# PV of both head quads in one PSUM bank, its last chunk between the next half's first angle sets

## The diff under test

The value columns of a half are laid out as (g q) in place of (q g), so that the 32 columns beginning 16 columns later hold the second quad's head. Both quads of a half then accumulate in bank 7, the first quad's heads at partitions 0, 32, 64, 96 and the second's at 16, 48, 80, 112. One copy per half takes the bank out, behind the normalisation at `m == 1` of the next half, and the ten stores of a half are issued together. Chunk 3 of the second quad leaves its place behind chunk 2: its left 256 columns stand behind angle set 2 of the next half, its right 256 behind set 3. In the last half of all it keeps its place. Waits on bank 6 for PV are gone.

```diff
+        v_flat = v_s[:, :, :, :].rearrange("p t h r -> p t (h r)")
-        o_sb = sb("o_sb", [P, QPH, L])
+        o_sb = sb("o_sb", [P, HALVES, L])
...
+        def by_head(src, half):
+            return src[:, VH * half:VH * (half + 1)].rearrange("p (q g d) -> p q g d", q=QPH, g=G)
+        def by_bank_row(dst, half):
+            return dst[:, VH * half:VH * (half + 1)].rearrange("p (g q d) -> p g q d", g=G, q=QPH)
...
-            def store_heads(i, q):
-                sp.wait_ge(b_o, i * NQ + q + 1 + COPY_CREDIT)
+            def store_heads(i, half):
+                sp.wait_ge(b_o, i * HALVES + half + 1 + COPY_CREDIT)
                 alone(sp, "sync")
...
+                for q in range(QPH):
+                    at = half * UNITS + q * G
+                    for g in range(G):
+                        sp.dma_start(oT_d[...], o_sb[R * g + RQ * q:R * g + RQ * q + HD, half, :]).then_inc(b_st[half], 16)
+                    row_at = RQ * q + HD
+                    sp.dma_start(den_d[...], o_sb[row_at:row_at + R * (G - 1) + 1:R, half, :]).then_inc(b_st[half], 16)
...
-            def attend(b, q, t):
-                bank = (BK_B, BK_A)[q % QPH]
+            def attend(half, q, t, cols=slice(0, L), ends=True):
                 for g in range(G):
-                    mm = nc.tensor.matmul(ps[R * g:R * (g + 1), bank, :], v_s[:, t, q * G + g, :],
-                                          acc[:, (q % QPH) * G + g, L * t:L * (t + 1)],
-                                          start=(t == 0), stop=(t == TC - 1))
-                if t == TC - 1:
+                    at = (half * UNITS + g * QPH) * R + RQ * q
+                    mm = nc.tensor.matmul(ps[R * g:R * (g + 1), BK_B, cols], v_flat[:, t, at:at + R],
+                                          acc[:, q * G + g, L * t + cols.start:L * t + cols.stop],
+                                          start=(q == 0 and t == 0), stop=(q == QPH - 1 and t == TC - 1 and ends))
+                if t == TC - 1 and ends:
                     mm.then_inc(b_pv, 1)
+            def attend_last(half, part):
+                attend(half, 1, TC - 1, slice(part * L // 2, (part + 1) * L // 2), part == 1)
...
                     for s in range(SETS, SETS_HALF):
                         angle_set(b, half, s)
+                        if s < SETS + 2 and not (first and half == 0):
+                            attend_last(1 - half, s - SETS)
...
-                        attend(b, QPH * half, t)
-                    if half == 0:
-                        pe.wait_ge(b_v, b * HALVES + 2)
-                        if not first:
-                            pe.wait_ge(c_z, b)
-                    elif further:
...
+                        attend(half, 0, t)
                     pe.wait_ge(b_sig, b * UNITS_ROW + (half + 1) * UNITS)
-                    for t in range(TC):
-                        attend(b, QPH * half + 1, t)
+                    for t in range(TC if end else TC - 1):
+                        attend(half, 1, t)
...
-            def copy_pv(b, q):
-                slot, half = q % QPH, q // QPH
...
-                nc.vector.tensor_copy(o_sb[:, slot, :], ps[:, (BK_B, BK_A)[slot], :]).then_inc(b_o, 1)
+            def copy_pv(b, half):
+                dve.wait_ge(b_st[half], b * STORES * 16 + STORE_CREDIT)
+                dve.wait_ge(b_pv, b * NQ + QPH * (half + 1) + PV_CREDIT)
+                nc.vector.tensor_copy(o_sb[:, half, :], ps[:, BK_B, :]).then_inc(b_o, 1)
...
                     if m == 1:
-                        copy_pv(b, 1)
                         if not first:
                             normalise_x2(b)
+                        copy_pv(b, 0)
...
-                copy_pv(b, 0)
                 add_sines(b, 1, second_half)
...
-                copy_pv(b, 2)
```

More of the change, by code:

```diff
@@ L14 @@
 R = P // G
+RQ = R // 2
 HALVES = 2
@@ L235, in build @@
         b_o = sem("b_pv_copied")
-        b_st = [sem(f"b_heads_stored_{slot}") for slot in range(QPH)]
+        b_st = [sem(f"b_heads_stored_{half}") for half in range(HALVES)]
         b_den = sem("b_denominators_loaded")
@@ L274, in by_token @@
             return ps[:, bank, :].rearrange("p (t d) -> p t d", t=TC)
+        def by_head(src, half):
+            return src[:, VH * half:VH * (half + 1)].rearrange("p (q g d) -> p q g d", q=QPH, g=G)
+        def by_bank_row(dst, half):
+            return dst[:, VH * half:VH * (half + 1)].rearrange("p (g q d) -> p q g d", g=G, q=QPH)
         block = ctx.enter_context(nc.Block())
@@ L292, in build @@
         SET_CREDIT, SINE_CREDIT, PV_CREDIT, COPY_CREDIT = SETS, SINS, QPH, 1
-        STORES = G + 1
+        STORES = UNITS + QPH
         STORE_CREDIT = 16
@@ L445, in _ @@
                 sp.dma_start(x1_d[r], px[r]).then_inc(f_stx[r], 16)
-            for slot in range(QPH):
-                sp.sem_inc(b_st[slot], STORE_CREDIT)
+            for half in range(HALVES):
+                sp.sem_inc(b_st[half], STORE_CREDIT)
             sp.sem_inc(c_st, STORE_CREDIT)
@@ L461, in next_pair @@
                     load_pair(i + 1, pair + 2 - PAIRS)
-            def store_heads(i, q):
-                sp.wait_ge(b_o, i * NQ + q + 1 + COPY_CREDIT)
+            def store_heads(i, half):
+                sp.wait_ge(b_o, i * HALVES + half + 1 + COPY_CREDIT)
                 alone(sp, "sync")
[L467 to L471, removed]
+                for q in range(QPH):
+                    at = half * UNITS + q * G
+                    for g in range(G):
+                        sp.dma_start(oT_d[bass.ds(i, 1), (at + g) * HD:(at + g + 1) * HD, :].rearrange("o d l -> d (o l)"),
+                                     o_sb[R * g + RQ * q:R * g + RQ * q + HD, half, :]).then_inc(b_st[half], 16)
+                    row_at = RQ * q + HD
+                    sp.dma_start(den_d[bass.ds(i, 1), at:at + G, :].rearrange("o h l -> h (o l)"),
+                                 o_sb[row_at:row_at + R * (G - 1) + 1:R, half, :]).then_inc(b_st[half], 16)
             def spread_row(d, i):
@@ L477, in load_denominators @@
             def load_denominators(i):
-                for slot in range(QPH):
-                    sp.wait_ge(b_st[slot], (i + 1) * HALVES * STORES * 16 + STORE_CREDIT)
+                for half in range(HALVES):
+                    sp.wait_ge(b_st[half], (i + 1) * STORES * 16 + STORE_CREDIT)
                     alone(sp, "sync")
@@ L532, in row @@
                 if not first:
-                    store_heads(i - 1, NQ - 1)
+                    store_heads(i - 1, 1)
                     load_denominators(i - 1)
@@ L547, in row @@
                 store_heads(i, 0)
-                store_heads(i, 1)
                 if more:
@@ L557, in row @@
                     store_out(i - 1)
-                store_heads(i, 2)
             row(0, True, True, True, False)
@@ L565, in _ @@
             row(LAST, False, False, False, True)
-            store_heads(LAST, NQ - 1)
+            store_heads(LAST, 1)
             load_denominators(LAST)
@@ L740, in beside_first_half @@
                             if not first:
-                                pe.wait_ge(b_o, b * NQ - 1 + COPY_CREDIT)
+                                pe.wait_ge(b_o, b * HALVES + COPY_CREDIT)
                         mm = transpose(BK_B, wa, s - X_T_FROM)
@@ L753, in beside_first_half @@
                     if s == V1_FROM:
[L754 to L757, removed]
+                        pe.wait_ge(b_xq, min(b + FIRST, B) if isinstance(b, int) else b + FIRST)
+                        if not first:
                             pe.wait_ge(b_h, b * 16)
@@ L770, in beside_second_half @@
                         pe.wait_ge(a_n2, b + 1)
-                        pe.wait_ge(b_o, b * NQ + 1 + COPY_CREDIT)
+                        pe.wait_ge(b_o, b * HALVES + 1 + COPY_CREDIT)
                     mm = transpose(BK_B, wa, s - X1_T_FROM)
@@ L784, in beside_second_half @@
                     if s == V0_FROM:
-                        pe.wait_ge(b_o, b * NQ + 2 + COPY_CREDIT)
+                        pe.wait_ge(b_v, b * HALVES + 2)
+                        if not first:
+                            pe.wait_ge(c_z, b)
                         pe.wait_ge(b_h, (b + 1) * 16)
@@ L939, in _ @@
             act.wait_ge(s_wps, 1)
-            act.activation(wvT[:, :], ps[:, 0, 0:P], ACT.Copy).then_inc(s_wsb, 1)
+            for half in range(HALVES):
+                ins = act.activation(by_bank_row(wvT, half), by_head(ps[:, 0, 0:P], half), ACT.Copy)
+            ins.then_inc(s_wsb, 1)
             act.activation(woT[:, :], ps[:, 0, P:2 * P], ACT.Copy).then_inc(s_wsb, 1)
@@ L1104, in _ @@
             nc.vector.tensor_copy(gb_bc[:, :, :], ps[:, 5, P:3 * P].rearrange("p (a n) -> p a n", a=2))
-            nc.vector.tensor_copy(bv_bc[:, :], ps[:, 5, 3 * P:4 * P])
+            for half in range(HALVES):
+                nc.vector.tensor_copy(by_bank_row(bv_bc, half), by_head(ps[:, 5, 3 * P:4 * P], half))
```

(15 more changed lines are left out.)

## The program it belongs to

```python
q = (x @ Wq.T + bq).reshape(B, L, H, hd).transpose(0, 2, 1, 3)   # B=16, L=512, H=16, hd=8
k = ...; v = ...
sim = jnp.einsum('bhid,bhjd->bhij', q, k) / jnp.sqrt(hd) / temp
scores = jnp.zeros_like(sim)
for fi, freq in enumerate(FREQS):                                # five frequencies
    scores = scores + alpha[:, fi] * jnp.sin(TWO_PI * sim / freq + phi[:, fi])
w = jax.nn.sigmoid(scores)
w = w / (jnp.sum(w, axis=-1, keepdims=True) + 1e-10)
out = jnp.einsum('bhij,bhjd->bhid', w, v)                        # called PV here
out = layernorm(out.reshape(B, L, D) @ Wo.T + bo) * gamma + beta
```

## Where the time went without the edit

| | |
|---|---|
| median of 3 runs | 3071.57 us (3071.43 to 3076.71) |
| profiled execution | 3074.34 us, span 3072.5 us |
| ScalarE busy | 2906.7 us (95%) |
| VectorE busy | 2751.3 us (90%) |
| TensorE matmuls busy | 2121.9 us (69%) |
| sines (L995) | 1728 sets, 1498 ns each |
| additions (L1334) | 1024, about 2347 ns each |
| sigmoids (L1002) | 256, 1991 ns each |
| copies of PV (L1216) | 64, 692 ns each |
| sines waiting for angles (L680), whole span | 25.0 us in 43 waits, the longest 3.7 us |
| sines waiting for additions (L1334) | 29.5 us in 83 waits |

### One profiled run, no edit

One profiled execution on the slowest core, in us unless ns is written; L12 is line 12 of the kernel. 1 busy time (PEld: TensorE's weight loads), 2 busy tenths in 40 slices (PEclk: granted clock), 3 DMA queues, 4 the chain that ended last, 5 costly groups with the idle time before them and its releaser, 6 DMA issues.

```text
span 3072.5 us, 30937 instructions
## 1 busy us (share of the span) xinstructions
PE 2121.9 (69%) x8193; PEld 1079.3 (35%) x8193; DVE 2751.3 (90%) x2412; ACT 2906.7 (95%) x2091; POOL 239.3 (8%) x347
## 2 busy tenths in 40 slices
PE   2767777766767766767766667776677766677764
PEld 2433334333334333334333334333334333333331
DVE  3799899899999999899999999989999999889785
ACT  1899999999999999999999999999999999999995
POOL 1010100101010000100101010000100101010000
PEclk9999899999999999899999999989999999989996
DMA  4555555444555445555444555445555444555320
GB/s 80 147 108 110 110 123 126 91 104 106 110 129 116 96 101 111 109 122 126 92 102 106 110 129 117 96 100 111 109 122 128 92 101 103 110 127 118 80 64 20
DMA packets 101193, 327.32 MB, mean 107 GB/s; under 512 B 37787, under 2 KB 38818, under 8 KB 78498
## 3 DMA queue, kind: packets, MB, share of 16 engines
q1 hardware_dynamic: 73410, 243.81, 33.2%
q0 software_dynamic: 27360, 82.66, 15.9%
q10 hardware_dynamic: 384, 0.39, 0.0%
HBM read 216.08 MB, written 103.55 MB: 104 GB/s over the span
## 4 chain that ended last, share of the span: by engine, by line
ACT 51%; issue 23%; DVE 15%; PE 6%; SPq 3%; ACTq 1%; DMA 0%; DVEq 0%; POOL 0%; POOLq 0%
ACT sins L995 37%; DVE acc L1334 14%; ACT acc L1002 12%; PE ps L688 4%; PE ps L680 2%; ACT L1002 1%; SPq L429 1%; SPq L384 1%; ACTq L993 1%; SPq L377 0%; ACT hc L1008 0%; SPq L417 0%; PE ps L616 0%; ACT wa L1015 0%; SPq L419 0%
## 5 line engine op out<-in xcount | busy, mean ns | idle before, releaser
L995 ACT ACTIVATE sins<-ps 128x1536 f32<-128x1536 f32 (+1 forms) x1728 | 2313.8, 1498 | 55.2 <-DVE acc L1334 29.5
L680 PE MATMUL ps<-qt,kt 128*128 128x512 f32 x5120 | 1655.2, 433 | 609.0 <-ACT sins L995 557.7
L1334 DVE SCALAR_TENSOR_TENSOR acc<-acc,ratio,sins 128x2048 f32<-128x2048 f32 x768 | 1753.3, 2348 | 0.0
L680 PEld LDWEIGHTS ps<-qt,kt 128*128 128x128 f32 x5120 | 841.4, 190 | 1324.2 <-ACT sins L995 1172.5
L1334 DVE SCALAR_TENSOR_TENSOR acc<-sins,ratio 128x2048 f32<-128x2048 f32 x256 | 591.6, 2343 | 62.5 <-ACT sins L995 62.5
L688 PE MATMUL ps<-acc,v_s 128*32 128x512 f32 x2048 | 324.2, 754 | 292.5 <-ACT acc L1002 290.7
L1002 ACT ACTIVATE acc<-acc,alpha_s 128x2048 f32<-128x2048 f32 x256 | 490.9, 1991 | 0.4
L688 PEld LDWEIGHTS ps<-acc,v_s 128*32 128x32 f32 x2048 | 55.7, 121 | 549.1 <-ACT acc L1002 429.5
L1216 DVE COPY o_sb<-ps 128x512 f32<-128x512 f32 x64 | 44.3, 692 | 132.4 <-ACT sins L995 98.1
L895 POOL DMA_DIRECT2D q_image<-q_hi x60 | 35.1, 584 | 1378.7 <-DMA kt<-k_image 1325.8
L898 POOL DMA_DIRECT2D k_image<-k_sp x180 | 100.7, 567 | 3.9 <-issue 3.9
(11 more groups left out here) (125 smaller groups left out, 734.8 us busy)
## 6 DMA issues: line engine op xcount, KB each, us to landing
qt<-q_image SPq DMA_DIRECT2D x504, 320.0 KB, 5.9
q_image<-q_hi POOLq DMA_DIRECT2D x60, 640.0 KB, 12.6
kt<-k_image SPq DMA_DIRECT2D x252, 128.0 KB, 6.8
k_image<-k_sp POOLq DMA_DIRECT2D x180, 128.0 KB, 15.8
q_image<-q_lo POOLq DMA_DIRECT2D x30, 640.0 KB, 13.1
oT_scratch<-o_sb SPq DMA_DIRECT2D x256, 16.0 KB
hc<-oT_scratch SPq DMA_DIRECT2D x16, 256.0 KB, 2.7
xc<-x_scratch SPq DMA_DIRECT2D x16, 256.0 KB, 2.8
```

The source lines that it names most:

```text
L680: mm = nc.tensor.matmul(ps[:, (s % SETS) * BANKS_SET + i, :], kt[:, slot, a, P * kb:P * (kb + 1)], qt[:, slot, f, :], start=True, stop=True)
L995: act.activation(ring[:, at:at + hi - lo, :], ps[:, bank:bank + hi - lo, :], ACT.Sin, scale=-TWO_PI_DOWN).then_inc(b_sin, 1)
L1334: ins = nc.vector.scalar_tensor_tensor(out=acc[:, unit, :], in0=before, scalar=ratio[:, h, f - 1:f], in1=sins[:, m % SINS, :], op0=ALU.mul ...
```

## On the chip

About level: a run takes 0.37% less time than it did.

The changed kernel takes 3062.39 us (median of 6 runs, 3060.07 to 3063.03) against 3072.1 us before (6 runs), a ratio of 0.9963 with a 95% interval of 0.9951 to 0.9976. The profiled execution has a span of 3061.2 us (before 3072.5).

The account below looks back on a forecast made before the run. The prediction took ScalarE to set the pace at the turns between halves, with idle there on the path: 3071.6 - 15.8 (turns) + 1.9 (end) + 0.3 (setup) = 3058 us, range 3054 to 3068.

Parts of the forecast that it names:

- the gain of the turns: 31 turns between halves: ScalarE's idle of 0.51 us each falls on the path and goes, 15.8 us together.
- ScalarE sets the pace at the turn, and the missing 0.51 us are TensorE's: Turn between halves: third angle set waits behind sixteen PV matmuls (3.64 us); moving four takes out about 0.9 us.
- These waits are close to all that ScalarE loses to the angles: Idle at the 31 turns, 15.8 us together, was claimed to be nearly all of ScalarE's loss to the angles.
- The two pieces just fit between the sets: After the turn: postponed pieces of about 0.45 us each fit into some 0.57 us free per angle set.
- The room of 0.57 us per set: Between angle sets: two sets take TensorE 1.65 us against 2.79 us for two sines, leaving some 0.57 us each.
- VectorE follows, its copy fits: After the turn: the 0.69 us copy ends 0.4 us before VectorE's earlier first addition, so it doesn't hold that up.
- The copy saved counts for nothing: VectorE, each half: the copy saved lies beside the path, so nothing was counted for it.
- The end costs 1.9 us: Program end: ten stores in a row instead of five follow the last PV, costing another 1.87 us.
- The 0.3 us for the setup: Setup: two more small copies, put at 0.3 us of added time.

## Looking back

### Why the prediction held, and where its sum was off

The main cause: the last chunk of each half's PV, postponed between the next half's first angle sets, takes 0.86 us of PV (3.64 to 2.78 us) from between the last sigmoid and the third angle set, where ScalarE, which makes the sines, had stood 0.51 us at each of the 31 turns between halves. All 31 waits are gone, 16.8 us. With that part alone on the old two banks and two copies the kernel took 3059.2 us against 3072.8; with the single bank and copy alone it took 3073.7. The measured 3062.4 us lies in the range of 3054 to 3068, 4.4 us above the predicted 3058. The direction and the cause were right; the sum had the gain of the turns too small and left out two costs.

- **ScalarE sets the pace at the turn, and the missing 0.51 us are TensorE's.** Right, but it gave more than the 15.8 us predicted. The waits were 16.8 us, since a few turns had waited longer. A sine that waits also starts without overlapping the one before (1.45 us later and not 1.33, beside the wait), so by a half's fourth sine ScalarE was 20.9 us earlier, summed over the halves.
- **These waits are close to all that ScalarE loses to the angles.** Wrong: they were 16.8 of 25.0 us. Another 2.2 us stood at the end of 6 halves, and these grew (see below).
- **The two pieces just fit between the sets.** Not quite: this term stood at nothing and was 3.6 us. The room of 0.57 us per set came from the 2.79 us of two sines, but two sines lie 1.33 us apart, and a set with a piece took TensorE 1.47 us. Two pieces used up the 0.2 us by which the third set was ready early, so the fifth and sixth sine came later by 0.12 us together at each turn, in waits too short to be listed. With only half the chunk postponed the third set began 0.38 us later, its sine waited 0.1 us and the piece then delayed the fourth set; each half was 0.26 us longer than in the changed kernel, and the kernel took 3071.8 us.
- **VectorE follows, its copy fits.** Right: the copy ended 0.35 us ahead of the first addition (0.4 predicted), which began 6.90 us after the table load, not 7.42.
- **The copy saved counts for nothing.** Right: VectorE worked 19.5 us less, and without the postponed chunk the sines took 2325.2 us for 31 halves with 32 copies against 2326.1 with 64.
- **The end costs 1.9 us.** 2.2 measured (56.5 against 54.3 us from the last table load), the ten stores in a row as predicted. The 0.3 us for the setup can't be seen: the first sines' table load starts at 80.4 us, before at 80.7.
- **Nothing else was in the sum.** It had only turns, end and setup, and it left out TensorE's clock. Near a half's end TensorE's granted clock falls from 1.00 to 0.50. Before, that hit the last angle set in 6 of 31 halves; in the changed kernel in 14, with 5.0 us of waits for 2.2. With small extra matmuls in the late sets of each half the falls all came after the last set, no sine waited there, and the kernel took 3054.9 us. Against that run the sines of the 31 halves took 6.4 us more in the changed kernel: the cost of its falls, about 3.5 us of it new. The Trainium skill, "TensorE: Matmul & The Clock Gate", section "What's actually happening", says that the chip sets this clock by how busy TensorE has lately been; that more work removed the early falls agrees.
- **A term of chance.** The sines of the first half took 85.9 us, 1.5 more than before. Over the six kernels profiled they took 84.0 to 88.2 us, in no order of their changes, while VectorE waited 6.6 to 11.2 us for a store of the setup. It isn't put down to the change.

So it was in part luck that the time came within 4.4 us: 5.1 us of gain beyond the 15.8 us predicted, by the fourth sine, stood against 3.6 us for the pieces and 3.5 us at the ends of halves.

What stays open is why postponing the chunk brings the clock's fall forward: both kernels with the whole of it and no added work had 14 or 15 such halves, the one with half of it 18, the two without it 5 or 6. In the kernel before the fall came 79.0 to 79.6 us after the table load in 19 of 31 halves; in the changed kernel, whose halves without a late wait are 0.57 us shorter, it came anywhere between 72.3 and 80.6 us. No run parts the shifted matmuls from the shorter half.

### What to carry to other kernels

Where the pacing engine waits for another by a fixed time at each turn of a loop, look for work in front of the needed product that nobody needs yet, and move at least as much as is missing, with enough to spare that the moved pieces don't delay the next product. Reckon the room between products by how far apart the starts of the pacing engine's instructions lie (1.33 us here) and not by how long one lasts (1.45 us). Count such a gain per turn from the idle time and not from the busy time of an engine beside the path: one copy less per half brought nothing. After such a move read the granted clock at the places where TensorE has little slack; if it falls there, cheap extra work may pay.

### What the runs showed of the hardware

The granted clock fell though TensorE had no long pause: in the half shown it was busy 4.06 of 6 us and then 1.62 of 2 us before the fall. In the 7 us before the fall no idle gap was over 0.9 us in any of the 14 halves where it came ahead of the last set. The Trainium skill, "TensorE: Matmul & The Clock Gate", section "Why this matters for your kernels", ties a drop to idle gaps between bursts of matmuls; here it came with short gaps alone. The fall moved from half to half by a few tenths of a microsecond (72.3, 72.5, 72.6, 72.8, 72.9 us after the table load in five halves in a row) and then, in the next, came behind the last set (80.1 us), so that like halves of one run differ by 0.5 us.

At the beginning of a half, sines of 128x1536 that don't wait start 1.33 us apart though each lasts 1.45 us; after a wait the overlap of 0.12 us is lost too.
